# Normalised rows scaled and shifted by ScalarE instead of VectorE in two of four stages

**Profiler page.** The page is one execution under the profiler, slowest core; times in us unless marked ns, Lnnn a source line. Parts: engine busy times, 40 slices in busy tenths (PEclk is TensorE's granted clock), DMA queues, the critical chain, the costliest instruction groups (busy, mean ns, idle before and its releaser), DMA issues.

```text
span 528.5 us, 19137 instructions
## 1 busy us (share of the span) xinstructions
PE 491.7 (93%) x7612; PEld 405.6 (77%) x7612; DVE 299.0 (57%) x886; ACT 232.3 (44%) x716; POOL 173.4 (33%) x293
## 2 busy tenths in 40 slices
PE   6999889989998899999999999998979999999994
PEld 6548777777798788889766666665878888888994
DVE  5553475756566645542742676785584555555552
ACT  2312455555501277567242333333216566675630
POOL 4423165655312534532440000000033544545320
PEclk9999999999999999999999999998989999999998
DMA  8999511111178101111236399830101111111105
GB/s 252 295 319 276 180 46 49 46 49 43 39 236 291 40 25 42 38 28 45 74 120 179 103 289 257 238 105 31 60 6 35 34 41 41 40 43 34 33 25 179
DMA packets 50358, 56.88 MB, mean 108 GB/s; under 512 B 6106, under 2 KB 43612, under 8 KB 50271
## 3 DMA queue, kind: packets, MB, share of 16 engines
q1 hardware_dynamic: 44046, 44.54, 29.1%
q0 software_dynamic: 4992, 10.23, 7.0%
q10 hardware_dynamic: 1232, 0.89, 0.7%
HBM read 42.66 MB, written 12.98 MB: 105 GB/s over the span
## 4 chain that ended last, share of the span: by engine, by line
PE 80%; DVE 8%; DMA 5%; issue 4%; ACT 1%; SPq 1%; ACTq 0%; DVEq 0%; POOLq 0%; POOL 0%
PE bank L876 14%; PE bank L853 13%; PE bank L861 11%; PE bank L1062 5%; PE bank L831 4%; PE bank L878 4%; PE bank L772 3%; PE bank L919 3%; PE bank L921 3%; PE bank L1098 2%; PE bank L1085 2%; PE bank L992 2%; PE bank L955 2%; PE bank L969 2%; PE bank L834 2%
## 5 line engine op out<-in xcount | busy, mean ns | idle before, releaser
L669 ACT ACTIVATE hidt<-bank,tile_bias 128x64 f32<-128x64 f32 x544 | 117.0, 343 | 89.9 <-PE bank L861 89.9
L563 POOL DMA_INDIRECT y_rows<-gather,store_row x52 | 60.4, 1161 | 116.4 <-DVE gather L1343 114.0
L772 PE MATMUL bank<-ident 128*128 128x128 f32 x524 | 66.7, 287 | 3.9 <-POOL token_at L521 3.9
L876 PE MATMUL bank<-w,hidt 128*64 x384 | 69.7, 330 | 0.0
L878 PE MATMUL bank<-arena,hidt 128*64 128x192 f32 x384 | 67.9, 327 | 0.0
L853 PEld LDWEIGHTS bank<-xt,arena 128*64 128x64 f32 x1856 | 61.7, 138 | 7.8 <-DVE xt L1322 5.9
L772 PEld LDWEIGHTS bank<-ident 128*128 128x128 f32 x524 | 63.6, 201 | 4.8 <-POOL token_at L521 3.9
L551 POOL DMA_INDIRECT gather<-x_rows,fetch_row x52 | 52.3, 1007 | 43.1 <-POOL fetch_row L548 31.1
L853 PE MATMUL bank<-xt,arena 128*64 128x64 f32 x1856 | 63.2, 223 | 3.3 <-DVE xt L1322 2.2
L1311 DVE COPY arena<-w 128x768 f32 (+1 forms) x128 | 53.0, 475 | 14.4 <-issue 12.7
L861 PE MATMUL bank<-xt,arena 64*64 64x64 f32 x1856 | 51.9, 224 | 6.3 <-issue 5.6
(11 more groups left out here) (188 smaller groups left out, 835.2 us busy)
## 6 DMA issues: line engine op xcount, KB each, us to landing
w<-in_w_b SPq DMA_DIRECT2D x8, 576.0 KB
w<-in_w_d SPq DMA_DIRECT2D x8, 576.0 KB, 6.7
x_rows<-xn SPq DMA_DIRECT2D x20, 192.0 KB, 4.0
arena<-in_fc SPq DMA_DIRECT2D x8, 384.0 KB, 7.4
w<-in_w_b SPq DMA_DIRECT2D x8, 384.0 KB
w<-in_w_d SPq DMA_DIRECT2D x8, 384.0 KB, 4.7
xn<-y_rows SPq DMA_DIRECT2D x12, 192.0 KB, 3.3
q_rows<-w SPq DMA_DIRECT2D x3, 768.0 KB, 4.3
```

Source lines behind the costliest of these rows:

```text
L563: pool.indirect_dma_start(out=y_rows, out_offset=bass.IndirectOffsetOnAxis(store_row[u][:, :], 0), in_=y[u], in_offset=None).then_inc(stor ...
L669: last = act.activation(hidt[u][:, n * per + k, own], h_ps[u][n][:, k * P + half * SEG:k * P + (half + 1) * SEG], ACT.Gelu, bias=tile_bias ...
L772: pe.matmul(scratch[:, 0:P], ident[:, :], ident[:, :], start=True, stop=True)
L876: pe.matmul(y_banks[u][0:SEG, 0:C], hidt[u][:, k, 0:SEG], s.w_out[:, ds(e, 1), k, :], start=(k == 0), stop=(k == s.chunks - 1))
```

**Old kernel.**

- time, median of 3 runs: 529.63 us (529.35 to 530.51)
- profiled execution, its own time: 530.21 us
- its span: 528.5 us
- busy: TensorE matmul, VectorE, ScalarE, GpSimd: 491.7, 299.0, 232.3, 173.4 us
- chain that ended last: TensorE, VectorE, DMA, ScalarE: 80%, 8%, 5%, 1%

**Computes.**

```python
x = x + _L0_conv_ref(_ln_c(x), ...)      # 8 experts, two per token, and a shared one
t = t + _L0_ffn_ref(_ln_t(t), ...)       # 8 experts, one per token
x = x + _L1_conv_ref(_ln_c(x), ..., 12)  # attention, 12 heads, relative positions
t = t + _L1_ffn_ref(_ln_t(t), ...)       # 8 experts, two per token

def _ln_c(v, eps=1e-06):                 # _ln_t: eps=1e-05
    m = jnp.mean(v, axis=-1, keepdims=True)
    s = jnp.var(v, axis=-1, keepdims=True)
    return (v - m) / jnp.sqrt(s + eps)
```

**Modification.** VectorE no longer scales rows in B and Cn. For a group it takes `scaled` = -mean * rstd, one number per row, and ScalarE computes rstd * x + `scaled` for each of its tiles. In B, ScalarE does so for three groups ahead of its first copy of a turned tile and for the fourth ahead of copy 4; in Cn, for each group ahead of that group's copies. A and D are as before.

```diff
+        scaled = sb("scaled", [P, NT])
+        shifts = sem("shifts")
...
+            def scale_rows(s, g):
+
+                act.wait_ge(shifts, (GROUPS if s is Cn else 0) + g + 1)
+                for t in range(g * GROUP, (g + 1) * GROUP):
+                    act.activation(xn[:, t, :], x[:, t, :], ACT.Identity, scale=rstd[:, t:t + 1], bias=scaled[:, t:t + 1]).then_inc(s.xn, 1)
+
             def front(s):
                 for t in range(NT):
+                    if s is B and t == 0:
+                        scale_rows(B, 0)
+                        scale_rows(B, 1)
+                        scale_rows(B, 2)
+                    if s is B and t == 4:
+                        scale_rows(B, 3)
                     act.wait_ge(s.xt_ps, t + 1)
...
             for t in range(NT):
+                if t % GROUP == 0:
+                    scale_rows(Cn, t // GROUP)
                 act.wait_ge(c_xt_ps, t + 1)
...
             def scale_group(s, g):
                 dve.wait_ge(s.rstd, g + 1)
+                if s in (B, Cn):
+                    ts = slice(g * GROUP, (g + 1) * GROUP)
+                    dve.scalar_tensor_tensor(scaled[:, ts], mean_var[:, ts, 0], -1.0, rstd[:, ts], ALU.mult, ALU.mult).then_inc(shifts, 1)
+                    return
                 for t in range(g * GROUP, (g + 1) * GROUP):
```

**After the run.** The edit cost 1.6% of the run time.

| | time, median | ratio to before, 95% interval |
|---|---|---|
| before, in the same comparison | 530.85 us | |
| changed kernel | 540.12 us (537.99 to 541.11) | 1.0164 (1.0135 to 1.0192) |

The kernel is slower by 1.64% of 530.85 us, 8.7 us. The prediction had 3.0 + 0.5 = 3.5 us. The ratio compares the fast executions as a whole and not the two medians, which lie 9.27 us apart.

A forecast was written before the change was run, and what follows sets the result against it. It took the second stage's front as bounded by the chain from TensorE's transposes through ScalarE's copies to the router's logits. Sum: 529.6 + 3.0 (second stage) + 0.5 (attention) = 533.1 us; predicted 533.0 us, range 531.6 to 534.8 us.

The forecast's parts named there:

- 3.0 + 0.5 = 3.5 us: Predicted slowdown: 3.0 us in the second stage from a late first copy, 0.5 us in the attention.
- Direction: Whole kernel: predicted slower, with chances of 0.90 slower, 0.05 the same and 0.05 faster.
- The first copy of a turned tile 3.0 us late: Second stage, ScalarE: three groups scaled first, so the first copy starts near 160.3 to 160.4 us instead of 157.34 us.
- the sum behind 3.0 us: Second stage: third group's factors ready at 160.30 - 0.82 + 0.17 = 159.65 us, then 0.65 us of scaling before the first copy.
- TensorE takes the front in order and can't make up for this, so the logits and all that follows come 3.0 us later: Second stage's front: the late first copy passes on to the router's logits and everything after, 3.0 us later.
- 0.65 us a pair of scalings on ScalarE: ScalarE, two activations a group: 0.65 us a pair, estimated from its pairs of 96x256 copies.
- 0.5 us in the attention, from scaling between the copies: Attention, from the second group on: 0.65 us of scaling follows each pair of copies on ScalarE; 0.5 us later.
- VectorE's shorter groups: VectorE: each group ends about 0.4 us earlier; if waits absorb the late copy, 529.6 - 0.8 = 528.8 us; faster: 0.05.

**Why the prediction of 533.0 us was wrong.**

Main cause: in the second stage (B) ScalarE scales three groups of rows ahead of its first copy of a turned tile, so TensorE sits idle for 2.73 us, and its granted clock then falls from 1.00 to 0.50, from 2.4 to 1.2 GHz, for the rest of that stage's front (the transposes, copies and router's matmuls of all tiles). Up to the router's logits the late copy costs that stage 3.28 us and half clock 4.25 us. With ten matmuls that no result uses (filler) put into that idle time alone, the clock stayed at 1.00, the stage took 4.43 us less, and the kernel took 533.45 us instead of 540.12 us. With the late first copy alone, and no work moved to ScalarE, the kernel before went from 531.03 to 538.71 us and its clock to 0.50.

- **Direction: right.** Slower, by 8.7 us of 530.85 us (ratio 1.0164, interval 1.0135 to 1.0192).
- **The first copy of a turned tile 3.0 us late: right, in part by luck.** It was 3.28 us later, counted from the stage's first addition, and nothing behind it absorbed the delay. In the sum behind 3.0 us, misses partly cancelled: the pair of scalings took 0.98 us, not 0.65 us; the second addition came 0.26 us later for a wait that the change did not bring; and VectorE's groups followed each other 1.67 us apart instead of 2.17 us, 0.50 us earlier each and not 0.41 us.
- **"TensorE takes the front in order and can't make up for this, so the logits and all that follows come 3.0 us later": this step failed.** It took TensorE's time per tile as fixed. The logits came 7.53 us later: 3.28 us from the copy, and 4.25 us because the same front, from first copy to logits, took 12.14 us at half clock instead of 7.89 us. The filler matmuls behind it, still at half clock, held up the routing's matmuls, and the whole stage took 8.03 us more. The prediction did not ask what TensorE does while it waits. It has no filler there; in the kernel before it waited only 0.25 us for the first copy, at a clock of 1.00.
- **0.65 us a pair of scalings on ScalarE: too small.** It was taken from copies of 96x256, 0.38 us each; a scaling of 128x192 took 0.534 us though it has fewer elements a row, 0.98 us a pair. In the second stage this is part of the 3.28 us. The Trainium skill, page "ScalarE: Activation LUTs", section "What ACT_TABLE_LOAD costs", gives 186 ns + 0.833 ns an element, and about 93 ns for each scale or bias that is read per row; an estimate by that page is 186 + 0.833 x 192 + 2 x 93 = 532 ns. The trace agrees, with a median of 534 ns.
- **0.5 us in the attention, from scaling between the copies: right in its mechanism, undersized.** The trace shows 0.83 us, from the same 0.98 us pair between the copies. With only the attention's rows scaled by ScalarE the whole time was 532.24 us, 1.1 us over, not told apart from no change; that stage's start was 0.98 us longer.
- **VectorE's shorter groups: right.** From the start of the scaling, or of the short operation in its place, to the next addition it went from 0.58 us to 0.07 us. In the second stage the chain that ended last led through these groups to the late copy, so two shorter groups, 1.0 us, made the copy that much less late, as the prediction's sum had it with 0.82 us.

The two levels are those of the Trainium skill, page "TensorE: Matmul & The Clock Gate", section "What's actually happening": throttled by default, and activity releases the throttle. The trace agrees in the levels, 1.00 and 0.50, and in the direction: the fall follows the idle time, and filler in its place prevents it. Not every stretch that the profile shows as busy released it: TensorE stayed at 0.50 through 162 to 174 us, busy for 12.00 of 12.00 us.

**What to carry to other kernels.**

When a change lets TensorE wait for an engine at one new place, ask for two prices: the delay itself, and what the matmuls behind it take if the granted clock falls to half, as it did here behind waits of 2.73 and 2.91 us; up to the logits these were 3.28 us and 4.25 us. Work that is moved to an engine must be placed by what that engine releases next: scaling three groups ahead of the first copy cost the second stage 8.03 us, and the same scaling between the copies 0.23 us. A wait that can't be avoided can be filled with matmuls that no result uses, which gave the second stage 4.43 us back here.

**What was not expected of the hardware.**

- The clock fell after TensorE had resumed, not while it was idle: idle until 159.72 us, clock 1.00 in 159 to 161 us, 0.58 in the microsecond from 161. With the late copy alone it resumed at 161.90 us, had 1.00 in the microsecond from 162 and 0.56 in that from 163.
- It stayed low in a front that the profile shows as busy throughout: from 162 to 174 us TensorE is busy for 12.00 of 12.00 us at 0.50. It came back, with 0.59 in the microsecond from 174 and 1.00 in that from 175, when a row of 28 filler instructions had begun at 174.08 us; that the filler brought it back is not shown. In the kernel before, the same front ran at 1.00.
- A shorter wait was followed by the fall in one execution and not in another. In the fourth stage TensorE waits 1.68 us for GpSimd in both kernels; in the profiled execution of the kernel before this ended at 391.18 us and the clock was 0.50 from 394 to 396 us, in that of the changed kernel it ended at 397.42 us and the clock was 1.00 through 404 us. So these traces show no length of wait that is safe; they show the fall behind 2.73 and 2.91 us in the second stage, and none where filler left 0.94 us.
- With scale and bias read per row, ScalarE's 128x192 activation took longer (0.534 us) than VectorE's scaling of the same tile (0.373 us) and than ScalarE's own 96x256 copy (0.38 us).
